# Entities brought into pair order by TensorE products instead of a second load

## The diff under test

The second load of the entities is taken out. In its place TensorE multiplies the copy that is loaded first (`ent_nat`) with the even or the odd columns of the identity, in four parts of two products of 512 columns each, ahead of the first turn, and ScalarE copies the four results from PSUM into `ent_sb`. The two small products of the entities' scores (`q_highest`, `q_order`, `q_to_all`) move from behind pair 3 to behind pair 1, and `p_to_all` from behind pair 13 to behind pair 11. The rows of p that VectorE copies become 0 and 1 (they were 1, 2 and 3), and ScalarE copies the six others behind the histogram.

```diff
--- before.py
+++ after.py
@@ -57,8 +57,7 @@
 ROWS = N // 512
 CODES_AT = 7
 PART_AT = (8, 12)
-ENT_AFTER = 5
-ROWS_EARLY = (1, 2, 3)
+ROWS_EARLY = (0, 1)
 
 
 def attention_layernorm(nc, x, adj, ent_blocks, turned_in, weights_in, out):
@@ -174,10 +173,12 @@
         hist = ps("hist", [P, 512], fp32)
         misc = ps("misc", [P, 512], fp32)
         row_ps = misc[:, :].bitcast(bf16)
+        ordered = [hist, misc, acc[0], acc[1]]
 
         w_in = sem("w_in")
         nat_in = sem("nat_in")
-        ent_in = sem("ent_in")
+        ent_mm = sem("ent_mm")
+        ent_placed = sem("ent_placed")
         adj_in = [sem(f"adj_in{i}") for i in range(RAWS)]
         late_in = sem("late_in")
         x_in = sem("x_in")
@@ -283,22 +284,12 @@
 
             return pair_tile[:, at:at + n].bitcast(dtype).rearrange("p (n h) -> p n h", h=2)[:, :, k]
 
-        def load_entities(engine, k):
-
-            src = ent_blocks.rearrange("(p h) (r c) f -> h c p r f", h=2, c=2)
-            for c in range(2):
-                dst = ent_sb[c * P // 2:(c + 1) * P // 2, :, :].rearrange("p (r h) f -> p r h f", h=2)
-                engine.dma_start(dst[:, :, k, :], src[k, c]).then_inc(ent_in, 16)
-
         @block.sync
         def _(sp):
             sp.dma_start(w_sb[:, :], weights_in).then_inc(w_in, 16)
             sp.dma_start(ent_nat[:, :, :], ent_blocks).then_inc(nat_in, 16)
             for g in range(NG):
                 sp.dma_start(x_sb[:, TILE0[g]:TILE0[g] + SIZES[g], :], rows(x, g)).then_inc(x_in, 16)
-            sp.wait_ge(adj_in[ENT_AFTER], 16)
-            for k in range(2):
-                load_entities(sp, k)
             for g in range(NG):
                 if g < NG - 1:
                     sp.wait_ge(y_done, g + 1)
@@ -353,6 +344,14 @@
             act.wait_ge(const_done, 2)
             act.activation(rstd[:, :], mhalf[:, :], ACT.Exp)
 
+            def place_entities(n):
+
+                h, r = n % 2, NB // 4 * (n // 2)
+                act.wait_ge(ent_mm, n + 1)
+                dst = ent_sb[:, :, :].rearrange("p (r h) f -> p h r f", h=2)
+                act.activation(dst[:, h, r:r + NB // 4, :], ordered[n][:, :].rearrange("p (r f) -> p r f", f=F),
+                               ACT.Copy).then_inc(ent_placed, 1)
+
             def p_row(c):
                 act.wait_ge(p_mm, c + 1)
                 if c == 0:
@@ -436,17 +435,16 @@
                 else:
                     features_taken.then_inc(acc_free, 1)
 
+            for n in range(4):
+                place_entities(n)
             for j in range(GROUP_PAIRS):
                 store_pair(j)
                 if j == CODES_AT:
                     act.wait_ge(offs_done, 2)
                     act.activation(codes[:, :, :], offs, ACT.Exp, bias=code_bias[:, :], scale=SPAN * LN2).then_inc(codes_done, 1)
-                if j == GROUP_PAIRS - 2:
-                    p_row(0)
             copy_hist(0)
-            for c in range(1, ROWS):
-                if c not in ROWS_EARLY:
-                    p_row(c)
+            for c in range(len(ROWS_EARLY), ROWS):
+                p_row(c)
             act.wait_ge(bias_done, 3)
             for g in range(NG):
                 for b in range(NB):
@@ -761,9 +759,23 @@
                 ins = pe.matmul(acc[0][:, F * k:F * k + F], a_rep[:, k, :], w_sb[:, 0:F], start=True, stop=True)
             ins.then_inc(wa_mm, 1)
 
+            def order_entities(n):
+
+                h, r = n % 2, NB // 4 * (n // 2)
+                if n == 0:
+                    pe.wait_ge(nat_in, 16)
+                    pe.wait_ge(ident_done, 3)
+                if n == 2:
+                    pe.wait_ge(wa_done, 1)
+                src = ent_nat[:, :, :].rearrange("p (r c) f -> p c r f", c=2)
+                for c in range(2):
+                    ins = pe.matmul(ordered[n][c * P // 2:(c + 1) * P // 2, :], identf[:, h::2], src[:, c, r:r + NB // 4, :],
+                                    start=True, stop=True)
+                ins.then_inc(ent_mm, 1)
+
             def q_highest():
                 pe.wait_ge(qm_done, 2)
-                pe.wait_ge(ident_done, 3)
+                pe.wait_ge(ent_placed, 4)
                 pe.matmul(misc[0:2, 0:P], qm[:, :], identf[:, :], start=True, stop=True).then_inc(qm_mm, 1)
 
             def q_order():
@@ -782,9 +794,9 @@
 
                 pe.wait_ge(pcol_step, 2)
                 if c - 2 in ROWS_EARLY:
-                    pe.wait_ge(p_rows_early, ROWS_EARLY.index(c - 2) + 1)
+                    pe.wait_ge(p_rows_early, c - 1)
                 elif c >= 2:
-                    pe.wait_ge(p_rows, 1 + max(0, c - 2 - ROWS_EARLY[-1]))
+                    pe.wait_ge(p_rows, c - 1 - len(ROWS_EARLY))
                 for t in range(4):
                     ins = pe.transpose(acc[c % 2][:, P * t:P * t + P], pcol[:, 4 * c + t:4 * c + t + 1].to_broadcast([P, P]), identf[:, :])
                 ins.then_inc(p_mm, 1)
@@ -850,7 +862,7 @@
                 pe.wait_ge(w_done, i + 1)
                 if i == 0:
                     pe.wait_ge(p_rows, ROWS - len(ROWS_EARLY))
-                    pe.wait_ge(ent_in, 64)
+                    pe.wait_ge(ent_placed, 4)
                 if b == 0 and g:
                     pe.wait_ge(acc_free, g)
                 part = wts[:, i % SLOTS, :]
@@ -914,26 +926,27 @@
                     add_hist(hists[0])
                     hists[0] += 1
 
+            for n in range(4):
+                order_entities(n)
             pe.wait_ge(ident_done, 4)
             for j in range(GROUP_PAIRS):
                 turn_pair(j)
-                if j == 3:
+                if j == 1:
                     q_highest()
                     q_order()
                     q_to_all()
                 if j == 11:
                     p_highest()
+                    p_to_all()
                 if j == 13:
-                    p_to_all()
-                    for c in range(2):
-                        p_row(c)
-                if j == GROUP_PAIRS - 1:
-                    for c in range(2, 4):
+                    for c in ROWS_EARLY:
                         p_row(c)
                 hist_to(min(j - 1, 3 * (j - 9)))
             hist_to(GROUP_PAIRS)
+            p_row(2)
+            p_row(3)
+            spread_hist(0)
             p_row(4)
-            spread_hist(0)
             p_row(5)
             make_row(0)
             for c in range(6, ROWS):
```

## What the kernel has to compute

```python
x = _layernorm(x + gnn(x, entities, adj, W, a), axis=-1)

def gnn(item_embs, entity_embs, adj, W, a):      # 4096 items, 4096 entities, 64 features
    Wh, We = item_embs @ W, entity_embs @ W
    scores = (Wh @ a[:64, 0])[:, None] + (We @ a[64:, 0])[None, :]
    e = jnp.where(scores > 0, scores, 0.2 * scores)
    e = jnp.where(adj > 0, e, -9e15)             # adj: int32, 4096 x 4096, zeros and ones
    attention = jax.nn.softmax(e, axis=1)
    return jax.nn.elu(attention @ entity_embs + item_embs)
```

## Where the time went without the edit

| | before |
|---|---|
| median of 3 runs (lowest to highest) | 319.29 us (318.4 to 319.45) |
| the profiled execution: time, span | 319.05 us, 317.0 us |
| TensorE busy | 257.4 us (81%) |
| VectorE busy | 253.0 us (80%) |
| ScalarE busy | 231.0 us (73%) |
| GpSimd busy | 45.3 us (14%) |
| DMA, all queues | 21.53 MB, of which `adj` 16.78 MB |

### Profiler output for the unedited kernel

How to read it: one execution, slowest core, us unless ns; L and a number is a source line. 1 busy time by engine, 2 the same in 40 slices (tenths; PEclk the granted TensorE clock), 3 DMA queues, 4 the chain that set the end, 5 groups by cost and what they waited for, 6 DMA issues and landing times.

```text
span 317.0 us, 8509 instructions
## 1 busy us (share of the span) xinstructions
PE 257.4 (81%) x3620; PEld 137.4 (43%) x3620; DVE 253.0 (80%) x386; ACT 231.0 (73%) x345; POOL 45.3 (14%) x55
## 2 busy tenths in 40 slices
PE   1168610699998999999999999998999987898770
PEld 1045510467775444454544444443444433464350
DVE  2466760289789989999788999999899999799934
ACT  1033370179879988896987988879899787997871
POOL 8332110022221111202100000300000030000201
PEclk9999975599999999999999999999999999999995
DMA  6999999999999999999996566000000000000000
GB/s 165 180 103 104 119 117 117 108 104 105 106 105 107 104 105 105 105 105 103 115 106 52 38 43 51 6 2 33 2 4 2 2 0 2 33 4 3 2 33 17
DMA packets 39796, 21.53 MB, mean 68 GB/s; under 512 B 6032, under 2 KB 38864, under 8 KB 39632
## 3 DMA queue, kind: packets, MB, share of 16 engines
q0 software_dynamic: 33936, 16.78, 65.0%
q1 hardware_dynamic: 5824, 4.23, 5.5%
HBM read 70.29 MB, written 1.05 MB: 225 GB/s over the span
## 4 chain that ended last, share of the span: by engine, by line
PE 44%; issue 17%; DMA 14%; DVE 11%; ACT 8%; SPq 3%; POOL 2%; POOLq 0%; DVEq 0%; ACTq 0%
PE acc L861 22%; PE acc L864 10%; DMA ent_sb<-ent_blocks_dram 8%; PE pairs L810 7%; DMA raw<-adj_dram 6%; ACT wts L382 4%; DVE xm L633 4%; DVE wts L640 3%; PE hist L826 3%; SPq L291 3%; POOL raw L318 1%; PE acc L876 1%; ACT mask L369 1%; POOL rstd L327 1%; ACT drow L424 1%
## 5 line engine op out<-in xcount | busy, mean ns | idle before, releaser
L640 DVE SCALAR_TENSOR_TENSOR wts<-pb,q_bend,xm 128x1024 f32<-128x1024 f32 (+1 forms) x160 | 167.6, 1067 | 35.4 <-PE acc L864 35.0
L382 ACT ACTIVATE wts<-wts,q_bias,unit 128x1024 f32<-128x1024 f32 (+1 forms) x160 | 165.0, 1071 | 23.3 <-DVE wts L640 22.6
L861 PE MATMUL acc<-wts,ent_sb 128*32 128x512 f32 (+1 forms) x1280 | 148.5, 517 | 26.2 <-DMA ent_sb<-ent_blocks_dram 17.4
L864 PE MATMUL acc<-wts,onesf 128*32 128x256 f32 (+1 forms) x1280 | 92.1, 339 | 0.0
L864 PEld LDWEIGHTS acc<-wts,onesf 128*32 128x32 f32 x1280 | 45.4, 111 | 67.3 <-issue 56.4
L369 ACT COPY mask<-pairs 128x512 int32<-128x512 int32 (+1 forms) x80 | 36.8, 501 | 47.6 <-PE pairs L810 47.1
L861 PEld LDWEIGHTS acc<-wts,ent_sb 128*32 128x32 f32 x1280 | 37.2, 110 | 47.5 <-issue 20.9
L318 POOL DMA_DIRECT2D raw<-adj_dram x40 | 33.3, 833 | 156.6 <-PE pairs L810 155.8
L810 PE MATMUL pairs<-ident,raw 128*128 128x128 bf16 x512 | 39.5, 232 | 14.8 <-DMA raw<-adj_dram 14.8
L633 DVE TENSOR_TENSOR xm<-mask,drow 128x1024 uint16<-128x1024 uint16 (+1 forms) x80 | 46.3, 578 | 0.1
L810 PEld LDWEIGHTS pairs<-ident,raw 128*128 128x128 bf16 x512 | 31.6, 103 | 27.3 <-issue 19.4
(11 more groups left out here) (120 smaller groups left out, 112.2 us busy)
## 6 DMA issues: line engine op xcount, KB each, us to landing
raw<-adj_dram POOLq DMA_DIRECT2D x24, 512.0 KB, 34.2
raw<-adj_dram POOLq DMA_DIRECT2D x15, 256.0 KB, 12.4
ent_nat<-ent_blocks_dram SPq DMA_DIRECT2D x1, 1024.0 KB, 5.3
ent_sb<-ent_blocks_dram SPq DMA_DIRECT2D x4, 256.0 KB, 21.0
x_sb<-x_dram SPq DMA_DIRECT2D x3, 256.0 KB, 9.3
out_dram<-y SPq DMA_DIRECT2D x3, 256.0 KB, 2.0
x_sb<-x_dram SPq DMA_DIRECT2D x2, 128.0 KB, 8.8
raw<-adj_dram POOLq DMA_DIRECT2D x2, 128.0 KB, 22.4
```

Source lines behind the costliest of these rows:

```text
L382: act.activation(part, part, ACT.Exp, bias=q_bias[:, b:b + 1], scale=unit[:, :]).then_inc(w_done, 1)
L640: dve.scalar_tensor_tensor(wts[:, i % SLOTS, 0:n], pb[:, P * TILE0[g]:P * TILE0[g] + n], q_bend[:, b:b + 1], half_of(xm[:, i // 2 % (XS // ...
L861: pe.matmul(acc[0][to:to + Q, 0:n], ent_sb[:, b, Q * f:Q * f + Q], part[:, n * k:n * k + n], start=(b == 0), stop=(b == NB - 1))
L864: ins = pe.matmul(acc[1][Q * k:Q * k + Q, 0:P * m], onesf[:, 0:Q], part[:, P * t:P * t + P * m], start=(b == 0), stop=(b == NB - 1))
```

## On the chip

Change in run time: -2.3%.

| | before | after |
|---|---|---|
| median (lowest to highest) | 319.37 us (318.4 to 319.8) | 311.95 us (311.41 to 312.35) |
| ratio, 95% interval | | 0.9771 (0.9743 to 0.9798) |
| the profiled execution: time, span | 319.05 us, 317.0 us | 312.35 us, 310.3 us |
| TensorE, VectorE, ScalarE busy | 257.4, 253.0, 231.0 us | 264.4, 252.3, 233.5 us |
| DMA, all queues | 21.53 MB | 20.50 MB |

The change gains 7.4 us; the wait of 17.39 us that it removes is gone altogether. In brackets stands how long the engine was idle ahead of it, and for what.

What follows compares the result with a forecast made beforehand. The DMA engines, at their limit of 105 GB/s, were taken to bound the stage through adj's landing. Chunk 16 at 77 instead of 86.4 us gains about 9.5 us, with later work unchanged: 309.8 us, range 304.5 to 313.5.

Steps and rivals of the forecast that it cites:

- The wait would go, and the half clock behind it: Ahead of the first weighted product: 17.39 us of waiting and some 2.5 us at half clock go, 17 to 20 us.
- The wait would move to the turns of chunks 12 to 16: At these turns TensorE would wait for adj: chunk 16 lands near 77 us, TensorE would want it at about 68.
- The bytes taken out would bring `adj` 6.8 us forward: From 26 to 58 us adj gains 3.36 MB instead of 2.65 at 105 GB/s, so it comes 6.8 us earlier.
- Chunk 16 would be turned near 77 us: At the turn of chunk 16: near 77 us instead of 86.4, a gain of about 9.5 us.
- Behind chunk 16 nothing would change: After chunk 16: steps are twice as wide, loads get ahead again and TensorE's work is unchanged.
- The ordering products and the moved rows would cost nothing: Ahead of the first turn: products about 8.6 us, mostly within 8.11 us idle; delays and row shifts swallowed by adj waits.
- The way to a slower kernel, half clock all along that stage: From 41 us to chunk 16's turn: gaps keep the clock at 0.50, ending at 91 us, 324 us total; slower 0.03.

## Afterwards

### Why the prediction came out as it did

The main cause, outright: the change brought 7.4 us (319.37 to 311.95 us) instead of the 17.4 us of the wait that it removes because the landing of `adj` was a second limit of the same stage, close behind the first. The gain needs both: that TensorE no longer waits for the second load, and that this load no longer moves 1.05 MB among the loads of `adj`; neither alone is enough. With the load put back into a buffer that nobody reads and no wait for it, the kernel took 318.82 us; with the load taken out but TensorE still held until 57 us, 318.35 us; with both gone, 311.95 us. The place where it shows is the turn, TensorE's transposes, of chunk 16 of `adj` (the kernel has five groups of items, 0 to 4, with 32 steps each; a chunk is one load of four steps, and this one, the first of group 2, is turned ahead of its use, during step 24 of group 0): up to there TensorE could turn a chunk every 3.4 us (with the loads of chunks 8 to 16 halved it did), and one lands about every 5 us. Chunk 16 landed at 84.4 us before the change and at 77.9 us after it, and was turned at 86.3 and 77.96 us.

**The wait would go, and the half clock behind it, worth 17 to 20 us by itself: right as a bound.** With the chunks of that stage halved, so that no turn waited for `adj`, chunk 16 was turned 17.7 us earlier than before (at 68.62 us, where the forecast had 68) and the kernel took 302.68 us, 16.4 us less than before. The first product of the weights with the entities came at 42.99 us, not at 41: it waits 1.05 us for its weights, and the turn ahead of it came 0.9 us later.

**The wait would move to the turns of chunks 12 to 16, because `adj` lands at 105 GB/s: right.** They waited 2.06, 1.45, 1.48, 2.19 and 0.36 us, at chunks 11, 13, 14, 15 and 16, and the rate stayed at 104 to 106 GB/s. This limit was not to be seen in the waits of the kernel before: no turn waited in that stage. It could be read from the sum of bytes, as the forecast did, or from the trace's time between the issue of a load and its landing. Which part of the way from memory holds `adj` at this rate, no run shows.

The Trainium skill, "DMA: Bandwidth & Descriptors", section Specifications, gives 435 GB/s as the ceiling of the DMA fabric at the ports of SBUF, and 358 GB/s as the limit of HBM for one core, half of what two share. `adj` is stored in four bytes an entry and lands in one (the profile has 69.24 MB read from HBM for 20.50 MB moved), so 105 GB/s landed are, as an estimate, 420 GB/s read. That is above the second figure, which this run, with one core at work, does not bear out; it lies just under the first, but what lands is far below it, and no run here shows that this ceiling is what holds the loads.

**The bytes taken out would bring `adj` 6.8 us forward: right.** Chunk 16 landed 6.5 us earlier than before (77.9 against 84.4 us), and chunk 15 was turned 6.7 us earlier than with the load put back (72.93 against 79.63 us).

**Chunk 16 would be turned near 77 us, a gain of 9.5 us: the mis-sized term, by 1 us.** It was turned at 77.96 us, 8.4 us earlier than before. The term that was off is the lead of `adj` over TensorE in the kernel before, how long ahead of its turn chunk 16 had landed. The forecast put the landing at 83.5 us and the lead at 3 us (its own bytes and rates add up to a landing at about 83.0 us); the trace has it at 84.4 us, a lead of 2 us. So the gain at chunk 16 is 6.5 us of earlier landing and 1.9 us of lead, 8.4 us together.

**Behind chunk 16 nothing would change: wrong by 1.7 us in the profiled execution.** The 8.4 us won held to 255 us and fell to 6.7 us at the switch from group 3 to group 4, where TensorE idles 2.94 us and the granted clock then dropped to 0.53 over 3 us, and stayed at 1.00 in the kernel before. Together with the 1 us above this is why the profiled executions differ by 6.7 us and not by 9.5. The medians differ by 7.4 us; with times that scatter by 0.9 us after the change and by 1.4 us before it, that does not tell how often the 1.7 us are lost, and why the clock fell in one kernel and not in the other stays open.

**The ordering products and the moved rows would cost nothing: consistent.** The eight products that bring the entities into order run from 6.5 to 12.0 us, 5.5 us instead of the 8.6 us estimated, where TensorE idled before. With the old order of rows and products in the changed kernel, the first product of the weights came 1.0 us earlier, but chunk 16 was turned at 77.75 us, as with the new order, and the time was 312.79 us, with an interval that overlaps that of the change. The cost of the products by themselves was not tried.

**The way to a slower kernel, half clock all along that stage, did not come, but a part of it can.** The waits of up to 2.2 us ahead of the turns left the granted clock at 0.89 from 42 to 58 us and at 1.00 from 58 to 88 us. With the load put back the waits were up to 3.0 us, the clock fell again and again, to 0.86 from 64 to 88 us, and the last such fall, to 0.51 from 80.6 to 84.0 us, made the turn of chunk 16 1.4 us later than its landing.

### What to carry to other kernels

Before a wait is counted as gain, sum the bytes of all loads that run through it and compare the landing times with the times of use further on; the time from issue to landing in the trace of the kernel before gives them directly. A queue that no engine waits for now may be the next limit, a few microseconds behind. An early wait of one engine can cost little because it lets the loads build a lead meanwhile; the gain of removing it ends where that lead ends. A load that is replaced by work on an idle engine can be worth its bytes where other loads already move at their full rate (here 6.5 us for 1.05 MB), but only if the engine that used to wait no longer does: without its bytes and with the wait the kernel took 318.35 us.

### What the runs showed of the hardware that was not expected

**A gap of the same length can cost the clock or not.** At the switch from group 3 to group 4 TensorE does the same work behind the same idle time of 2.94 us. The time between two copies of ScalarE that enclose it (the row of the last group's offsets, and the sums of group 3) in the six kernels:

| kernel | us | granted clock in 3 us behind the gap |
|---|---|---|
| before | 9.45 | 1.00 |
| second load put back, no wait | 9.45 | 1.00 |
| the change | 11.13 | 0.53 |
| wait kept, no load | 11.14 | 0.57 |
| half chunks | 11.14 | 0.63 |
| old order of rows | 11.14 | 0.61 |

The cost is 1.69 us or nothing. The gap itself is 2.93 or 2.94 us in all six. These are one execution each, and the two kernels that kept the clock are those in which the gap comes at nearly the same time, 0.45 us apart. The Trainium skill, "TensorE: Matmul & The Clock Gate", Part 1, says that the monitor behind the clock runs free and does not start with the kernel; that the same gap falls differently in kernels shifted against each other fits that, and no run here shows the monitor itself. Waits of one length ahead of the turns differ in the same way: behind 2.26 us, with the load put back, the clock fell to 0.51 from 80.6 to 84.0 us, and behind 2.19 us, in the changed kernel, it was 1.00 from 72.9 to 78.0 us.

**The granted clock of the first microseconds is not what the matmuls show.** Before the change the windows give 1.00 from the start to 40 us, yet the first eight transposes took 1.01 us, and four took 0.61 us at 29.25 us and 0.40 us at 30.41 us. After the change, behind the ordering products, the same eight took 0.61 us:

```profile
9.99 2.02 PE L772 MATMUL acc<-ent_nat,identf 128*64 128x512 f32 x8
...
12.71 0.61 PE L822 MATMUL pairs<-ident,raw 128*128 128x128 bf16 x8 [0.70 <-DMA raw<-adj_dram]
...
18.61 1.04 PE L822 MATMUL pairs<-ident,raw 128*128 128x128 bf16 x8 [1.84 <-DMA raw<-adj_dram]
```

By the durations the engine ran at the lower level (1.2 GHz) up to some 30 us before the change, and at the higher one (2.4 GHz) here until 18.61 us, when gaps of 1.25 and 1.84 us lay behind it; from 20 us on the windows too say 0.50. Where the profile's clock has not yet changed once, the length of a matmul is the better witness.
